# Mixed adaLN block with tree attention and top-2 experts: separate buffers for the last half of normalised results, and the attention residual in halves

**Profile.** How to read it: one execution, slowest core, us unless ns; L and a number is a source line. 1 busy time by engine, 2 the same in 40 slices (tenths; PEclk the granted TensorE clock), 3 DMA queues, 4 the chain that set the end, 5 groups by cost and what they waited for, 6 DMA issues and landing times.

```text
span 1380.5 us, 39775 instructions
## 1 busy us (share of the span) xinstructions
PE 1219.3 (88%) x14648; PEld 1125.7 (82%) x14649; DVE 821.9 (60%) x2217; ACT 440.9 (32%) x805; POOL 586.8 (43%) x694
## 2 busy tenths in 40 slices
PE   5989989999999999999985449999999999999930
PEld 3878978888889888897874449999999999999920
DVE  5676877977879687787775533333333333333337
ACT  2443434434344343344432112222222222222200
POOL 3444446355653566544633140142250441507645
PEclk9999989999999999999986569999999999999965
DMA  4410030030030300402004221312122121214338
GB/s 161 137 52 2 3 100 33 2 104 28 31 103 2 101 32 2 131 2 86 32 3 143 92 71 36 102 38 101 38 101 101 35 100 40 95 38 131 97 100 268
DMA packets 70208, 99.14 MB, mean 72 GB/s; under 512 B 6544, under 2 KB 62496, under 8 KB 68816
## 3 DMA queue, kind: packets, MB, share of 16 engines
q1 hardware_dynamic: 51472, 58.25, 13.2%
q0 software_dynamic: 8256, 29.76, 6.4%
q10 hardware_dynamic: 10368, 9.44, 2.0%
HBM read 60.55 MB, written 36.88 MB: 71 GB/s over the span
## 4 chain that ended last, share of the span: by engine, by line
PE 74%; DVE 11%; POOL 6%; issue 4%; DMA 2%; ACT 1%; SPq 1%; DVEq 0%; POOLq 0%; ACTq 0%
PE pM L1227 11%; PE pA L938 11%; PE pA L1214 10%; PE pS L1214 10%; PE pA L955 9%; PE pY L1028 5%; PE pM L1069 5%; PE pS L960 3%; PE pY L1238 3%; DVE AT L1343 2%; POOL h L556 2%; PE pM L1059 1%; PE pM L1194 1%; PE pM L1088 1%; DVE x_sb L1289 1%
## 5 line engine op out<-in xcount | busy, mean ns | idle before, releaser
L674 ACT ACTIVATE work<-pA 128x512 f32<-128x512 f32 x224 | 132.0, 596 | 237.5 <-PE pA L938 123.2
L1715 DVE TENSOR_TENSOR YT<-pS,YT 128x704 f32<-128x704 f32 x72 | 64.2, 892 | 199.9 <-ACT YT L880 199.9
L938 PE MATMUL pA<-hT_h,big 128*128 128x512 f32 x512 | 171.4, 401 | 2.5 <-ACT work L674 1.1
L1227 PE MATMUL pM<-big,hT_h 128*128 x864 | 160.9, 286 | 6.4 <-issue 4.4
L1214 PE MATMUL pA<-big,hC_h 128*128 x576 | 147.4, 338 | 1.1 <-DVE hC_l L1702 1.1
L1227 PEld LDWEIGHTS pM<-big,hT_h 128*128 128x128 f32 x864 | 135.2, 189 | 12.5 <-issue 10.3
L1214 PE MATMUL pS<-big,hC_h 128*128 x576 | 138.9, 323 | 0.0
L1343 DVE STREAM_TRANSPOSE AT<-sm 32x256 f32<-32x256 f32 x256 | 111.1, 434 | 46.5 <-PE pY L1028 40.5
L880 ACT ACTIVATE YT<-pA 128x704 f32<-128x704 f32 x72 | 54.7, 760 | 210.1 <-PE pS L1214 210.1
L1227 PE MATMUL pM<-big,hT_l 128*128 x432 | 121.7, 282 | 0.0
L938 PEld LDWEIGHTS pA<-hT_h,big 128*128 128x128 f32 x512 | 96.8, 189 | 28.9 <-issue 3.1
(11 more groups left out here) (221 smaller groups left out, 2973.0 us busy)
## 6 DMA issues: line engine op xcount, KB each, us to landing
expert_rows<-zrow SPq DMA_DIRECT2D x8, 1152.0 KB, 6.8
YT<-dispatched_rows SPq DMA_DIRECT2D x72, 128.0 KB, 2.1
expert_rows<-YT ACTq DMA_DIRECT2D x72, 128.0 KB, 1.7
work<-w POOLq DMA_DIRECT2D x6, 1408.0 KB, 7.2
x_sb<-x SPq DMA_DIRECT2D x8, 512.0 KB, 7.5
xr<-x SPq DMA_DIRECT2D x8, 512.0 KB, 8.1
rows<-mod_rows SPq DMA_DIRECT2D x8, 512.0 KB, 8.7
x_after_attention<-x SPq DMA_DIRECT2D x8, 512.0 KB, 3.1
```

Source lines behind the costliest of these rows:

```text
L674: nc.scalar.activation(dst, src, ACT.Copy).then_inc(s_pe, 1)
L938: last = mm(pA[:, (KD + 7 * g + i) % 2, :], still, moving, start=(k == 0 and m == 0), stop=(k == KD - 1 and m == 2))
L1227: last = mm(pXY[:, 1, 0:D], still, moving, start=(c == 0 and m == 0), stop=(c == FC - 1 and m == 2))
L1715: v.tensor_tensor(hh[:, :, :], p13[1][:, :, 0:FF // 2], gg[:, :, :], ALU.mult).then_inc(s_mu, 1)
```

**Old kernel.**

| | before |
|---|---|
| median of 3 runs | 1383.28 us (1381.05 to 1384.68) |
| profiled execution, its own time | 1382.14 us |
| its span in the trace | 1380.5 us |
| PE busy | 1219.3 us (88%) |
| DVE busy | 821.9 us (60%) |
| ACT busy | 440.9 us (32%) |
| POOL busy | 586.8 us (43%) |
| chain that ended last | PE 74%, DVE 11%, POOL 6%, issue 4%, DMA 2% |
| mean granted TensorE clock | 0.938 of full speed |

**Reference program.**

```python
sa, ca, ga, sb, cb, gb = (mod[:, 0], mod[:, 1], mod[:, 2], mod[:, 3], mod[:, 4], mod[:, 5])
h = _layernorm(x, axis=-1) * (1 + ca) + sa
x = x + ga * _L0_attn_ref(h, L0_attn_w_qkv, L0_attn_w_out, L0_attn_b_out)
h = _layernorm(x, axis=-1) * (1 + cb) + sb
x = x + gb * _L0_ffn_ref(h, L0_ffn_router_w, L0_ffn_w1, L0_ffn_v1, L0_ffn_w2, L0_ffn_bias)

# in _L0_attn_ref, behind the levels of the pyramid:
out = Ysum / (Asum + EPS)[..., None]
out = out.reshape(b, HEADS, pad_to_len, DIM_HEAD).transpose(0, 2, 1, 3).reshape(b, pad_to_len, HEADS * DIM_HEAD)
out = out @ w_out.T + b_out

# in _L0_ffn_ref:
scores = jax.nn.softmax(xt @ router_w, axis=-1)
expert_weights, expert_idx = jax.lax.top_k(scores, TOP_K)
```

**Patch.** The high and low parts of the second half of the last batch get buffers of their own: the high part lies in a part of `big` that held attention weights, the low part in `hT_h` and `hT_l`, written by two instructions in place of one. ScalarE's copy for it no longer waits for the projection of half 0. In every batch the addition of the residual and the statistics are issued for each half of 256 tokens, behind that half's multiplication, where before both multiplications came first, then one addition over 512 tokens and the statistics of all four tiles.

```diff
--- before.py
+++ after.py
@@ -163,6 +163,15 @@
         YT = sb("YT", [P, 8, SEQ])
         YN_h, YN_l = (sb("YN_" + n, [P, 4, SEQ], F32R) for n in "hl")
         den = sb("den", [32 + HEADS, D])
+        YL_h = big[:, SLOT:SLOT + 4 * SEQ].rearrange("p (c n) -> p c n", c=4)
+        assert SLOT + 4 * SEQ <= 2 * WQ
+
+        def normed(b, half):
+
+            if isinstance(b, int) and b == BATCH - 1 and half:
+                return [YL_h[:, c, :] for c in range(4)], [buf[:, c, :] for buf in (hT_h, hT_l) for c in range(2)]
+            return [YN_h[:, c, :] for c in range(4)], [YN_l[:, c, :] for c in range(4)]
+
         rows = sb("rows", [P, 4, D])
         xr = sb("xr", [P, TT, D])
         x2 = sb("x2", [P, TT, D])
@@ -710,6 +719,9 @@
             def high_results(b, half):
 
                 act.wait_ge(s_yn, 8 * b + 12 + 4 * half)
+                if isinstance(b, int) and b == BATCH - 1 and half:
+                    copy(YL_h, YT[:, 4:8, :], s_yh)
+                    return
                 if some(3 * b + half):
                     act.wait_ge(s_op, 3 * b + half)
                 copy(YN_h[:, :, :], YT[:, 4 * half:4 * half + 4, :], s_yh)
@@ -1063,7 +1075,7 @@
                 pe.wait_ge(s_yl, 2 * b + half + 1)
                 for t in range(TT):
                     for c in range(4):
-                        results_ = (YN_h[:, c, t * P:(t + 1) * P], YN_l[:, c, t * P:(t + 1) * P])
+                        results_ = tuple(buf[c][:, t * P:(t + 1) * P] for buf in normed(b, half))
                         at = 4 * half + c
                         for m, (still, moving) in enumerate(parts(results_, (wout_h[:, at, :], wout_l[:, at, :]))):
                             last = mm(pM[:, t // 2, t % 2 * D:(t % 2 + 1) * D], still, moving,
@@ -1270,10 +1282,10 @@
         def _(dve):
             v = nc.vector
 
-            def stats(b, src, bn, mv, s_bn, s_mv):
-                for t in range(TT):
+            def stats(b, src, bn, mv, s_bn, s_mv, tiles=range(TT)):
+                for t in tiles:
                     v.bn_stats(bn[:, t, :], src[:, t, :]).then_inc(s_bn, 1)
-                for t in range(TT):
+                for t in tiles:
                     needed = held(dve, TT * b + t + 1)
                     dve.wait_ge(s_bn, 1)
                     dve.wait_ge(s_bn, needed)
@@ -1387,7 +1399,14 @@
                     v.tensor_tensor(YT[:, c, :], pM[:, c % 2, :], YT[:, c, :], ALU.mult).then_inc(s_yn, 1)
 
             def low_results(b, half):
+
                 dve.wait_ge(s_yh, 2 * b + half + 1)
+                if isinstance(b, int) and b == BATCH - 1 and half:
+                    for i, buf in enumerate((hT_h, hT_l)):
+                        last = v.tensor_tensor(buf[:, :, :], YT[:, 4 + 2 * i:6 + 2 * i, :],
+                                               f32(YL_h[:, 2 * i:2 * i + 2, :]), ALU.subtract)
+                    last.then_inc(s_yl, 1)
+                    return
                 v.tensor_tensor(YN_l[:, :, :], YT[:, 4 * half:4 * half + 4, :], f32(YN_h[:, :, :]),
                                 ALU.subtract).then_inc(s_yl, 1)
 
@@ -1397,14 +1416,15 @@
                 if some(16 * b):
                     dve.wait_ge(s_x2st, 16 * b)
                 for half in range(2):
+                    part = slice(2 * half, 2 * half + 2)
                     dve.wait_ge(s_op, 3 * b + half + 2)
-                    v.tensor_tensor(x2[:, 2 * half:2 * half + 2, :],
+                    v.tensor_tensor(x2[:, part, :],
                                     pM[:, half, :].rearrange("p (t n) -> p t n", n=D),
                                     rows[:, 0:1, :].broadcast_to([P, 2, D]), ALU.mult).then_inc(s_xg, 1)
-                dve.wait_ge(s_xg, 2 * b + 2)
-                v.tensor_tensor(x2[:, :, :], x2[:, :, :], xr[:, :, :], ALU.add).then_inc(s_x2, 1)
-                dve.wait_ge(s_x2, b + 1)
-                stats(b, x2, bn2, mv2, s_bn2, s_mv2)
+                    dve.wait_ge(s_xg, 2 * b + half + 1)
+                    v.tensor_tensor(x2[:, part, :], x2[:, part, :], xr[:, part, :], ALU.add).then_inc(s_x2, 1)
+                    dve.wait_ge(s_x2, 2 * b + half + 1)
+                    stats(b, x2, bn2, mv2, s_bn2, s_mv2, (2 * half, 2 * half + 1))
 
             def normalise2(b):
                 dve.wait_ge(s_rs2, b + 1)
```

**Estimate beforehand.** The prediction took the last batch's tail, where nothing runs beside it, as what the change shortens. Its terms, 4.3 + 2.7 + 1.2 + 0.8 - 2.4, save 6.6 us, giving 1376.7 us, range 1373.0 to 1380.3.

**Outcome.**

| | before | after |
|---|---|---|
| median of 8 runs each | 1381.49 us | 1375.49 us |
| lowest and highest | 1377.40, 1385.59 us | 1373.02, 1378.89 us |
| profiled execution, its own time | 1382.14 us | 1377.41 us |
| its span | 1380.5 us | 1375.7 us |

What follows compares the result with a forecast made beforehand.

Steps and rivals of the forecast that it cites:

- The idle time: Last batch's projection: TensorE's whole idle stretch between half 0 and half 1 goes, saving 4.3 us.
- The clock: Last batch's projection: with no gap, half 1 goes on at the full clock, 2.7 us saved from its 8.6 us.
- The residual of the last batch: Behind the last matmul: half of the addition (1.24 us) and statistics (1.41 us) is done under the projection, saving 1.2 us.
- the store, the tables and the first expert tile all follow the residual: After the last batch: routing, store, tables and first expert tile follow the residual, so the end should move with it.
- The residual of the batch before the last: Batch 6: VectorE's 1.36 us idle between halves is filled with half 0's addition and statistics, saving 0.8 us.
- The middle batches: Six middle batches: split additions and extra waits lose 0.4 us each, charged in full behind the normalised rows: 2.4 us.

**Why the prediction was right, and which of its terms were off.**

The change gave the second half of the last batch's normalised results buffers of their own, and issued the residual's addition and the statistics in halves in all eight batches. It was forecast to save 6.6 us, from the 1383.28 us of the first three runs of the kernel before, and to end at 1376.7 us. It ended at 1375.49 us, 6.0 us below the 1381.49 us of the kernel before in eight runs, at a ratio of 0.9952 (0.9936 to 0.9968). The mechanism at the last batch was right; the cost in the middle batches was too small and on the wrong wait, and less of the shorter residual reached the end than was counted.

**The main cause is the projection of the last batch.** With shared buffers, its two halves and the idle time between them took 21.1 us; with buffers of their own, 13.8 us (12.9 to 14.3 us in the five traces with such buffers). With the buffers changed and nothing else, the kernel took 1375.92 us against 1382.31 us, a ratio of 0.9956; with the halves changed and nothing else, 1382.08 us, a ratio of 0.9998.

**The idle time, forecast 4.3 us: right.** TensorE waited from 754.6 to 758.9 us for a copy by ScalarE and a subtraction by VectorE that both needed the shared buffers free. After the change both run under the first half, and TensorE is busy for 13.79 of 13.81 us.

**The clock, forecast 2.7 us: right.** With the gap, the granted clock was back at 0.50, the lower of the two levels (1.2 GHz), when the second half began, and it came up to 1.00 only about 6 us into it: 8.6 us for 48 matmuls. With 34 filler matmuls in the gap, the gap's length unchanged, the clock stayed at 1.00 (2.4 GHz) and the 48 took 5.97 us. So a gap of 4.3 us cost 2.6 us more behind it, by one trace of each kernel; the filler kernel's time, at a ratio of 1.0000 (0.9976 to 1.0025), is too coarse to show it. The Trainium skill, "TensorE: Matmul & The Clock Gate", Part 1, says that the array's clock is gated to half when TensorE has been idle and comes back with sustained work; the trace agrees, with 0.50 behind the gap and 1.00 in its absence.

**The residual of the last batch, forecast 1.2 us: right up to the next step, but not all of it arrives.** From the end of the projection to the start of the inverse deviation it was 3.9 us and is 2.7 us. VectorE's work on half 0 ends 0.25 us before half 1's last matmul, so there is room for no more work under it. The forecast went on that the store, the tables and the first expert tile all follow the residual and that the end moves with it. From the projection's last matmul to the first expert rows it took 38.0 to 38.1 us in the three traces with one addition in the last batch, and 36.8, 37.3, 37.7, 37.7 and 37.7 us in the five with halves there. So 0.3 to 1.2 us of the 1.2 arrived, and in the profiled run of the change 0.3 us.

**The residual of the batch before the last, forecast 0.8 us: 0.6 us.** From its first multiplication to what follows the statistics VectorE took 5.64 us before and 5.05 us after; one of the halved additions took 0.97 us there instead of 0.69.

**The middle batches, forecast a loss of 0.4 us each: mis-sized, and put on the wrong wait.** VectorE's residual grew from 4.18 us to 4.82, by 0.64 us. The prediction charged this to a wait of TensorE behind the normalised rows (15.6 us in six batches). That wait did not change by 0.1 us. The delay came out earlier in the batch, in two new waits: 2.6 us for VectorE's pooled transposes and 1.0 us for the low part of the next batch's input, together 0.6 us per batch; the undisturbed period went from 88.2 to 88.8 us. For a delay of this size the charge in full was sound: 0.64 us of VectorE became 0.6 us of period. It is no rule for a larger one. With the additions issued for each tile of 128 tokens in the middle, which makes VectorE's residual 5.9 us long, the kernel took 1385.91 us, 10.9 us more than the whole change beside it; but its periods alternated between 88.3 us, no more than undisturbed ones before the change, and 92.9 us, and over five periods TensorE was idle for 4.7 us more than before and busy for 8.1 us more, on nearly the same matmuls at a lower clock. The term was mis-sized because it counted the additions and the extra waits, and took the rest as unchanged. From start to start in a middle batch, the multiplications take 0.13 us more (1.31 us back to back, two of 0.72 now), the additions 0.19 us more (two of 0.69 us for one of 1.23, with the step behind each), and the closing aggregation of the statistics 0.30 us more: 0.29 us for two tiles, as it took for four before, and now twice. The statistics themselves take the same. The Trainium skill, "VectorE: DVE Perf Modes", section on the TRN2 errata, gives (N + 151) / 0.96 ns for an fp32 addition of N elements, with 691 ns for 512; as an estimate from that formula 1024 take 1224 ns. The trace agrees with 0.69 and 1.23 us.

**What was given back on the way.** The hand-over as a whole, up to the first expert rows, became 7.6 us shorter, not the 8.5 us of its first parts (7.3 for the projection, 1.2 for the residual). The store of the residual, which is on the chain there, took 9.04 us in this trace and 8.44 in the one before, and the first small instruction of VectorE behind it 0.43 us for 0.18. The three traces with one addition in the last batch have stores of 8.44 to 8.54 us, the five with halves there 8.47 to 9.04, the whole change itself once 9.04 and once 8.47. Scatter of the transfer is thus a part of it; whether the halves also lengthen the store is not shown.

**What stays open.** Whether the halves in the middle batches cost the 3.6 us that six periods of 0.6 us make. Leaving them out there gave a ratio of 0.9946 against 0.9952 and 0.9954: the direction agrees, the size isn't resolved, because single periods are longer by 1.4 to 2.9 us where the clock stays low for longer, in kernels with and without the halves. The parts that the traces show for the change, 7.3 for the projection, 0.3 to 1.2 for the residual behind it, 0.6 for the batch before the last and -3.6 for the middle, make 4.6 to 5.5 us. The measured interval, 4.4 to 8.8 us, holds this sum and the forecast 6.6 alike, so that the total came out near the forecast is no proof of each term.

**What to carry to other kernels.**

At the tail of a pipeline, where no other batch fills the waits, look for a buffer that is shared between two steps only because in the steady state it costs nothing: space that is free by then makes the next step's copies run early, and the gain is the idle time plus what the clock loses behind it, here 4.3 and 2.6 us. Splitting an operation to start it early pays only where the engine would have been idle; where it is busy anyway, each extra piece costs its fixed part in every iteration (0.64 us for halves and 1.7 us for tiles, against at most 1.2 us saved once), so a split meant for the tail belongs in the tail's own code. That this is faster here is argued from the traces; the times did not resolve it (ratios of 0.9946 and 0.9952). A change of half a microsecond per iteration is read from the undisturbed period in the trace, and not from the total of one profile.

**What the runs showed of the hardware that was not expected.**

The waits of TensorE in the middle batches cost clock too, and not the same amount each time. The granted clock falls behind the wait of 2.6 us in each period, and in some for longer: among the periods of the kernels with one addition 88.2 us stands beside 89.6 and 89.8, and with halves 88.8 beside 91.6. With tiles, where a wait of 1.5 us for the transposes stands ahead of the other, the periods alternate between 92.9 and 88.3 us. In the short ones the clock fell right behind the wait of 1.5 us and was back at 1.00 before the next wait, of 1.1 us, behind which it stayed there. In the long ones it stayed at 1.00 behind the wait of 1.5 us and fell behind the next, of 2.6 us; it was at 0.50 for several microseconds on end, as in this stretch of the kernel with tiles:

```profile
467.00:469.00 2.00, 2.00 (x83) 1.65 (x72) 1.88 (x10) 0.00 (x0) 2.00 (x5) 0.50 0.03 8
469.00:471.00 2.00, 2.00 (x11) 2.00 (x11) 1.97 (x5) 0.00 (x0) 2.00 (x5) 0.50 0.05 18
471.00:473.00 2.00, 2.00 (x10) 2.00 (x11) 1.40 (x10) 0.83 (x2) 0.41 (x3) 0.50 0.99 330
```

TensorE is busy through all three rows, and the clock is still at the lower level. How soon it rose also varied at the last batch's projection: the same 96 matmuls without a gap took 12.93, 13.03, 13.78, 13.81 and 14.29 us, at mean clocks of 0.89, 0.88, 0.83 and 0.82 for the first four. A spread of that size, 1.4 us in one stretch alone, is as large as the smaller terms of this change; a single trace does not tell them apart by its total.
